# Four cross-attention layers and a feed-forward on one core: other job orders at the layer starts and in the wide slots, and unread TensorE products in idle stretches

### What does this kernel compute?

```python
# L0: layer norms, attention (narrow), residual, then the feed-forward
q, c = ln(x) @ wq + bq, ln(ctx)
x = x + softmax(q @ (c @ wk + bk).T / 4) @ (c @ wv + bv) @ wo + bo
x = x + gelu(ln(x) @ w1 + b1) @ w2 + b2
# L1: wide; rms norm of x, raw context, no scale
x = x + softmax((rms(x) @ wq) @ (ctx @ wk).T) @ (ctx @ wv) @ wo
# L2: wide; rotary embedding of q and k, mask, layer norm of the sum
x = ln(x + softmax(mask(rope(x @ Wq) / 8 @ rope(ctx @ Wk).T)) @ (ctx @ Wv) @ Wo)
# L3: narrow, as L0 with its own weights and without the feed-forward
```

### What does the change do?

It does five things.

- The load of L2's weights is issued after the load of context 1 in the wide block, and no longer ahead of it.
- In the narrow layers' FIRST the jobs stand in another order, K(1, 0) moves into the first slot, and the two stores of the kept context move among the strip transfers.
- In the wide slots the job V stands ahead of the job R at two places, weight splits stand ahead of the middle jobs, and the last step of L2's layer norm moves from slot 3 of one element to slot 1 of the next.
- `keep_busy` issues 128x128 products of the identity into a PSUM bank that nobody reads at that time: at L0's start, at the ends of L0 and L3, at the start and the end of the feed-forward, and at the start and the end of the wide block.
- Nothing of the result's arithmetic changes.

```diff
+        def keep_busy(dst, n):
+            for _ in range(n):
+                nc.tensor.matmul(dst[:, 0:128], ident, CON[:, 0:128], start=True, stop=True)
...
 # narrow layers: jobs
                 if q == 0:
+                    if s == 0:
+                        b_.append(("K", 1, 0))
...
-            FIRST = ([("W", 0, 0)] + ctx0 + [("W", 0, 1), ("K", 0, 0), ("K", 0, 1), ("X", 0, 0)] + [("Q", 0, t) for t in range(4)]
-                     + [("V", 0, 0), ("V", 0, 1)] + ctx1 + [("K", 1, 0)])
-            lead = len(ctx0) + 5
+            FIRST = ([("W", 0, 0)] + ctx0 + [("K", 0, 0), ("X", 0, 0), ("K", 0, 1), ("W", 0, 1)] + [("Q", 0, t) for t in range(4)]
+                     + ctx1 + [("V", 0, 0), ("V", 0, 1)])
+            lead = len(ctx0) + 1
...
 # narrow layers, SyncE
                     strips(0, 0)
-                    strips(0, 1)
                     if first:
                         sp.wait_ge(Z["c_normed"], 2)
                         load_context(sp, 3, CS[1], s_c[1])
+                    strips(0, 1)
+                    if first:
+                        keep(0)
                     strips(1, 0)
                     if first:
-                        keep(0)
                         keep(1)
...
 # narrow layers, TensorE
+                        keep_busy(PSB[:, 3, :], 6)
-                    for key in FIRST:
+                    for n, key in enumerate(FIRST):
                         job(key)
+                        if first and n in (0, KE):
+                            keep_busy(PSB[:, 3, :], 4 if n == 0 else 2)
...
                         for key in b_:
                             job(key)
+                        if (B - 1, 1) <= (s, q) <= (B, 2):
+                            keep_busy(begin(("P" if q == 0 else jobs_at(s, q + 1)[0][0][0], s - 1, 0) if q < 3 else ("O", s - 1, 0)), 4)
+                    keep_busy(PSB[:, 3, :], 9 if first else 0)
...
 # feed-forward, TensorE
+                    keep_busy(PSB[:, 3, :], 12)
                     for k in range(KE):
                         turn(0, k)
+                    keep_busy(PSB[:, 3, :], 7)
                     for u, i, t in stream():
...
+                    keep_busy(PSB[:, 3, :], 8)
...
 # wide layers: jobs
+                if d == 0 and 0 < s < NS:
+                    mid.append(("V", s, 2))
                 if d == 0 and s > 0:
                     mid.append(("R", s - 1, 1))
-                if d == 0 and 0 < s < NS:
-                    mid.append(("V", s, 2))
                 if d == 1 and s > 0:
                     mid.append(("O", s - 1, 0))
+                if d < 3 and s < NS:
+                    mid.append(("V", s, 3 + d))
                 if d == 2 and s < NS:
                     mid.append(("R", s, 0))
-                if d < 3 and s < NS:
-                    mid.append(("V", s, 3 + d))
...
 # wide layers, SyncE
-                    sp.wait_ge(Z["w_low"], 7)
-                    load_weights(sp, "L2")
                     for s in range(NS):
                         if s + 1 < NS:
                             sp.wait_ge(Z["c_low"], KE * (s + 1))
                             load_turned_context(sp, s + 1)
+                        if s == 0:
+                            sp.wait_ge(Z["w_low"], 7)
+                            load_weights(sp, "L2")
...
 # wide layers, TensorE
+                    keep_busy(PSB[:, 0, :], 9)
                     pe.wait_ge(Z["padded"], 1)
                     for key in FIRST:
                         job(key)
...
+                        if s == NS:
+                            keep_busy(PSB[:, 0, :], 4 if d == 0 else 14)
...
 # wide layers, VectorE (the splits move likewise on ScalarE)
+                        if d == 1 and B + 2 <= s <= NS:
+                            post(s - 2)
...
+                        for c in CHUNKS_AT.get((s, d), ()):
+                            split_low(c)
                         for key in mid:
                             job(key)
...
-                            if d == 3:
-                                post(s - 1)
...
-                        for c in CHUNKS_AT.get((s, d), ()):
-                            split_low(c)
```

More of the change, by code:

```diff
@@ L634, in _ @@
                     double(0)
-                    for key in FIRST[:lead - 3]:
+                    for key in FIRST[:lead]:
                         job(key)
                     split_high(2)
-                    for key in FIRST[lead - 3:lead]:
+                    for key in FIRST[lead:lead + 4]:
                         job(key)
                     split_high(1)
-                    for key in FIRST[lead:]:
+                    for key in FIRST[lead + 4:]:
                         job(key)
@@ L823, in _ @@
                     x_moments(2)
-                    for key in FIRST[lead:lead + 4]:
+                    for key in FIRST[lead + 4:]:
                         job(key)
@@ L829, in _ @@
                         context_moments(2)
-                    for key in FIRST[lead + 4:]:
-                        job(key)
                     x_norm(2)
@@ L1578, in _ @@
                                 context_high(s + 2, k)
+                        for c in CHUNKS_AT.get((s, d), ()):
+                            split_high(c)
                         for key in mid:
@@ L1584, in _ @@
                             job(key)
-                        for c in CHUNKS_AT.get((s, d), ()):
-                            split_high(c)
                 @block.vector
@@ L1792, in _ @@
                             job(key)
-                        if B < s < NS:
-                            if d == 2:
-                                post_stats(s - 1)
-                            if d == 3:
-                                post(s - 1)
+                        if B < s < NS and d == 2:
+                            post_stats(s - 1)
                         if s % 2 and s + 3 < B:
```

### What did one profiled run look like?

One profiled execution on the slowest core, in us unless ns is written; L12 is line 12 of the kernel. 1 busy time (PEld: TensorE's weight loads), 2 busy tenths in 40 slices (PEclk: granted clock), 3 DMA queues, 4 the chain that ended last, 5 costly groups with the idle time before them and its releaser, 6 DMA issues. The chain is left out here.

```text
span 2076.5 us, 49737 instructions
## 1 busy us (share of the span) xinstructions
PE 1940.1 (93%) x18664; PEld 1669.4 (80%) x18664; DVE 1383.3 (67%) x2711; ACT 1290.3 (62%) x3125; POOL 602.2 (29%) x740
## 2 busy tenths in 40 slices
PE   6899997988999999999999999999999998899997
PEld 5777775986888888888888888888888877777776
DVE  5777875554555545555577888888878874677774
ACT  3677775655556555555666666666666653677775
POOL 3223230000000000000047766866776751000000
PEclk9999998999999999999999999999999998999998
DMA  5544442102000000000001000000000001434441
GB/s 163 154 129 141 135 127 80 62 23 83 8 16 9 10 14 8 16 9 9 15 2 52 10 16 10 10 13 14 10 10 17 2 1 54 124 114 130 128 130 54
DMA packets 72853, 109.56 MB, mean 53 GB/s; under 512 B 7052, under 2 KB 62508, under 8 KB 72620
## 3 DMA queue, kind: packets, MB, share of 16 engines
q1 hardware_dynamic: 72332, 105.88, 16.9%
q10 hardware_dynamic: 288, 0.51, 0.1%
HBM read 69.18 MB, written 37.19 MB: 51 GB/s over the span
## 5 line engine op out<-in xcount | busy, mean ns | idle before, releaser
L1533 ACT ACTIVATE wide_P<-PS,MX 100x361 f32<-100x361 f32 x512 | 280.8, 562 | 178.6 <-DVE MX L1660 178.6
L623 ACT ACTIVATE L_P<-PS,MX 100x361 f32<-100x361 f32 x512 | 252.7, 565 | 121.5 <-DVE MX L753 121.3
L753 DVE TENSOR_REDUCE MX<-PS 100x2 f32<-100x722 f32 x256 | 219.9, 901 | 49.3 <-PE PS L509 49.0
L1660 DVE TENSOR_REDUCE MX<-PS 100x2 f32<-100x722 f32 x256 | 221.3, 901 | 26.7 <-PE PS L1401 26.3
L521 PE MATMUL PP<-CON,L_P 100*128 100x100 f32 x1536 | 185.9, 259 | 25.8 <-DVE L_PT L760 17.0
L521 PEld LDWEIGHTS PP<-CON,L_P 100*128 100x128 f32 x1536 | 153.2, 145 | 47.7 <-ACT L_P L623 33.4
L1408 PEld LDWEIGHTS PS<-CON,wide_P 100*128 100x128 f32 x1536 | 159.7, 140 | 24.1 <-ACT wide_P L1533 3.0
L1408 PE MATMUL PS<-CON,wide_P 100*128 100x100 f32 x1536 | 175.5, 249 | 1.4 <-ACT wide_P L1533 1.2
L1856 POOL TENSOR_TENSOR wide_AC<-wide_T,wide_COSM 128x362 f32<-128x362 f32 x128 | 130.0, 1016 | 154.2 <-ACT wide_T L1482 148.6
L1507 ACT ACTIVATE wide_V<-PJ 128x512 f32<-128x512 f32 (+1 forms) x126 | 75.3, 598 | 145.2 <-PE PJ L1321 143.3
L1421 PEld LDWEIGHTS PP<-wide_PT,wide_V 128*64 128x64 f32 (+1 forms) x3072 | 136.0, 136 | 32.5 <-issue 32.5
(11 more groups left out here) (242 smaller groups left out, 5369.5 us busy)
## 6 DMA issues: line engine op xcount, KB each, us to landing
strips<-L_KS SPq DMA_DIRECT2D x256, 90.5 KB
L_KA<-strips SPq DMA_DIRECT2D x64, 362.0 KB, 3.1
C<-ctx_t SPq DMA_DIRECT2D x32, 361.0 KB, 3.1
kept<-L_CTH SPq DMA_DIRECT2D x16, 361.0 KB, 4.6
kept<-L_CTL SPq DMA_DIRECT2D x16, 361.0 KB, 5.5
L_CTH<-kept SPq DMA_DIRECT2D x16, 361.0 KB, 4.2
L_CTL<-kept SPq DMA_DIRECT2D x16, 361.0 KB, 5.2
C<-in_ctx SPq DMA_DIRECT2D x8, 256.0 KB, 3.4
```

Of the source, the lines that this page charges most:

```text
L623: nc.scalar.activation(P[:, (4 * g + j) % 8, 0:SK], PSB[0:SQ, j, 0:SK], ACT.Exp, bias=MX[:, s % 2, 4 * q + j:4 * q + j + 1], scale=1.0).th ...
L753: nc.vector.tensor_reduce(MX[:, s % 2, 4 * q + 2 * i:4 * q + 2 * i + 2], PSB[0:SQ, 2 * i:2 * i + 2, 0:SK], AX.X, ALU.max, negate=True).the ...
L1533: nc.scalar.activation(P[:, (2 * g + i) % 4, 0:SK], score_bank(g, i)[0:SQ, 0:SK], ACT.Exp, bias=MX[:, s % 2, h:h + 1], scale=1.0, accum_ou ...
L1660: nc.vector.tensor_reduce(MX[:, s % 2, 2 * p:2 * p + 2], PSB[0:SQ, 2 * (g % 2):2 * (g % 2) + 2, 0:SK], AX.X, ALU.max, negate=True).then_in ...
```

### How long did it take before?

| what | before |
|---|---|
| median time, us | 2072.18 |
| the profiled execution's own time, us | 2078.45 |
| its span, us | 2076.5 |
| TensorE busy, us (share) | 1940.1 (93%) |
| VectorE busy, us (share) | 1383.3 (67%) |
| ScalarE busy, us (share) | 1290.3 (62%) |
| mean granted TensorE clock, share of full | 0.975 |

### What happened to the run time?

Run time went down by 1.0%.

The changed kernel takes 2053.03 us (median of four runs, 2047.98 to 2054.23); the kernel before took 2073.21 us beside it (2070.36 to 2076.41). The ratio is 0.9898, with a 95% interval of 0.9875 to 0.9921: 1.0% faster, or 16 to 26 us.

What follows compares the result with a forecast made beforehand. TensorE was taken to set the pace in the wide layers, leaving only edge waits and slow clock to win. 10 (L1's load order) + 13 (clock and orders) + 1 (wide slots) = 24 us, so 2072 - 24 = 2048 us, range 2034 to 2062.

Steps and rivals of the forecast that it cites:

- edges' clock and orders: At layer starts and ends: fillers keep the clock up and new orders help, about 16 us, of which 13 were taken.
- the wide slots: In the wide layers' slots: reordering jobs can win little, 1 us, as the longest wait is 11.2 us in all.
- the order of two loads at L1's start: At L1's start: loading context 1 first removes about 8 us of TensorE's 9.51 us wait, plus 2 of low clock: 10 us.
- the time at half clock would come back: If the clock stays up: 2.6 us at the feed-forward's start, 2.5 at L1's start, 2.7 at L3's start.
- a filler in front of a wait delays little: Where fillers stand before waits: each costs about 0.28 us of TensorE time, so it should delay little.
- L0's start with its new order: At the start of narrow layer L0: an estimated gain of 4 us, counted within the clock and orders.
- The way to the other side: In the wide slots: V ahead of R and later layer norm delay 128 slots by 0.4 us, ending at 2099; slower 0.04.

### Why the time fell as forecast, and where the sum's terms were off

The forecast was 2048 us with a range of 2034 to 2062, and the kernel takes 2053.03 us: 20 us faster than the 2073.21 of before, where 24 were forecast. That the total came out so near is luck: two errors largely cancel. The edges' clock and orders were forecast too high by 7 us or more, and the wide slots too low by about 7 to 12.

**The main cause: the order of two loads at L1's start.** In the kernel before, the load of context 1 stood in SyncE's queue behind the load of L2's 3 MB of weights, whose first use comes about 500 us later. That load waits until the buffer of L1's raw weights is free, 22.6 us up to 472.99, and the context waited with it. It was issued at 474.4 us, ScalarE could begin on it 9.6 us later, and TensorE stood idle for 9.51 us before the keys of element 1. The change issues it at 455.2 us, and the idle time is 0.92. With this order alone put back, the stretch from L0's last output projection to the wide block's first went from 165.9 to 176.9 us, which is the kernel before to 0.1 us, and the whole took 2067.05 us (median of ten), the only one of the put-back kernels whose time is clearly apart from the changed kernel's. The forecast put this term at 10 us (8 of wait and 2 of clock); it measured 11.0, of which 8.6 are the wait. This step was right in its mechanism, but two things in it were not: it took two merged issues of a context for one that lasts until 485.9 us, and it named only the transfers in front and not the queue's wait for the buffer, which delayed the issue; of the 9.51 us about 6.5 are the transfers and 3 the late issue, by an estimate that lets the load land 3.1 us after its issue, the profile's median for such a load, in place of 9.6. The Trainium skill, "DMA: Bandwidth & Descriptors", section "Two DMAs through the same engine are not ordered", states that within one queue of an engine the descriptors start in order, though pipelined; the trace is in line with it, as the context could be used only 9.6 us after its issue behind the weights.

**The clock and the orders at the edges: forecast 13 us, measured at most about 5.** The forecast said that filler products would keep the clock up, and that the time at half clock would come back. The first half is true: in 356 to 366, 366 to 376 and 450 to 460 us the granted clock was 1.00, 0.83 and 1.00 with fillers, and 0.58, 0.74 and 0.67 without. The second is not true of the whole: without any filler the stretch from L0's last output projection to the wide block's first took 166.4 us in place of 165.9. The higher clock gave about 2.7 us there, and the fillers took 2.2 back. The step that failed is that a filler in front of a wait delays little. The fillers behind L0's last projection stand ahead of the end of L0's program, which every engine waits for, so the feed-forward's first turn came 9.0 us after that projection and not 7.5; from the feed-forward's last turn to the wide block's first product it was 6.4 and not 5.7. Nor does a filler cost 0.28 us, the time of a turning product: it took 0.49 us at the lower level of the clock and 0.24 at the upper. Without fillers the whole took 2057.62 us, 4.6 more, but the intervals of the two kernels overlap, so a gain from the fillers is not shown. Most of the 4.6 us lies at L3's start, in one profile each (72.2 against 67.2 us). That is weak too: over the kernels with fillers the stretch varied from 66.3 to 70.8, and the kernel before, without them, has 69.8.

**L0's start with its new order: forecast 4 us, no gain seen.** L0's first output projection came later (84.9 us against 80.6, and 79.7 with the old order put back), and L0's last at the same time on average (356.0 us in five profiles against 356.1 in two). With the old order at both narrow layers' starts the whole took 2054.45 us, not told apart from the changed kernel. SyncE's chain of stores and loads ends last there: VectorE waited 9.16 us for a context load issued at 64.8 us, where it had waited 1.17 for one issued at 62.8. Earlier work on the other engines only lengthens such a wait.

**The wide slots: forecast 1 us, measured 12.5 in one pair of profiles.** This is the step that missed most. The forecast held that TensorE is nearly always busy in the wide layers, took the single longest row of waits, 11.2 us, as what could be won at most, and then took a tenth of it. The block's 31 gaps from one element's output projection to the next element's went from 1202.0 to 1189.5 us; in three other kernels with the same wide slots it was 1190.5 to 1194.4, so the gain is 7.6 to 12.5 us by the number of slow-clock stretches. Three things were not seen. First, the change from L1 to L2 was one gap of 46.3 us that went to 41.5. With the splits of L2's weights and the last step of its layer norm put back it was 44.6, with the layer norm alone 41.6, so about 3 us of the 4.8 are the splits: in the kernel before TensorE waited 1.49 us there for VectorE to finish the low halves of L2's weights, and in the changed kernel it did not. Second, L1's 14 gaps became 4.8 us shorter, though in all but the last of them TensorE is never shown idle for more than 0.23 us at a time: putting the value projection V ahead of R, the turn of the repeated inverses, gives 3.3 of it, a pair of elements taking 75.6 in place of 76.1 us. Behind R a product of V had waited for its bank, 0.74 us from the one's start to the other's where it is 0.29 now. A busy TensorE was no proof that nothing was to be won. Third, a pair of L2's elements went from 81.3 to 80.1 us, 0.4 by the layer norm's place and 0.8 by V ahead of R; seven pairs make about 8 us, of which three slow-clock stretches took 4.5 back. Put back alone, V ahead of R cost 2.7 us of the block and the other two moves 3.1, together 5.8 of the 12.5. Of the missing 6.7 us 4.5 are slow stretches, which were gone in both kernels; the rest stays open, as no kernel had all three moves put back and nothing else. All this is read from stages, in one profile each; the whole kernels (2053.44, 2055.95, and 2052.84 us with the layer norm alone) are not told apart from the changed one.

**The way to the other side** was that the new slot orders delay a bank in each slot. It did not happen: the waits for ScalarE's copies of the rotated keys, 14.8 us from 1125 to 1680 us, were gone, and waits at the scores grew in their place from 2.9 to 12.4.

### What carries over to other kernels?

Look in the load queue for a small load that is needed at once behind a large one that is needed late, and for what the large one waits for; its worth is the idle time in front of the consumer, and here moving the large load behind the small one gave nearly all of it. Read what a reordering can win from the spacing of a job that recurs in every iteration, not from the longest row of waits: a busy engine with no wait above 0.23 us still gave 0.5 us per pair. Fillers in front of the end of a program section delay the engines that meet there; here that took back most of what the higher clock gave. Where stages differ by a few slow-clock stretches, count these before crediting a change.

### What did the runs show of the hardware?

In otherwise dense work, waits of TensorE of 1.6 to 1.7 us were sometimes followed by the lower level of its clock, and sometimes not. In the changed kernel each pair of L2's elements had one wait at the scores, of 1.6 to 1.7 us in six cases and 2.5 in one; three of the seven were followed by a stretch at the lower level (granted 0.83 over ten us), and such an element took 42.7 in place of 41.2 us. In the same kernel with L2's weights ahead of context 1 it was six of seven, with the narrow layers' old order five, and with no fillers three. Where the waits were 0.9 to 1.2 us (with V behind R, with the layer norm back, and with splits and layer norm back) it was none of six in each of the three kernels; the one slow stretch there followed a wait of 2.6. In the kernel before, six waits of 1.5 us were followed by none. So a few tenths of a microsecond at one place went with 1.5 us more or less at the next.

The granted clock shown for the first stretch of a profile is not always to be trusted. Windows of the same length at L0's start, the kernel before and then the changed one:

```profile
12.00:22.00 10.00, 9.52 (x39) 8.86 (x40) 5.91 (x18) 2.73 (x5) 5.95 (x8) 1.00 0.74 177
```

```profile
12.00:22.00 10.00, 8.40 (x33) 7.72 (x33) 5.38 (x14) 4.24 (x9) 7.17 (x8) 0.51 0.75 177
```

One says 1.00 and the other 0.51, yet the same products of 362 columns start 0.30 us apart in both timelines, first the kernel before, then the changed one:

```profile
19.20 0.51 PE L369 MATMUL PJ<-L_CTH,L_WH 128*128 128x362 f32 x1
19.50 0.50 PE L369 MATMUL PJ<-L_CTL,L_WH 128*128 128x362 f32 x1
```

```profile
19.24 0.51 PE L377 MATMUL PJ<-L_CTL,L_WH 128*128 128x362 f32 x1
19.54 0.51 PE L377 MATMUL PJ<-L_CTH,L_WL 128*128 128x362 f32 x1
```

At 480 us, with 1.00 granted, such products of the changed kernel start 0.16 to 0.17 us apart, so both ran at the lower level here. In the kernel before the first record of the clock stands at 22.5 us; the 1.00 is what is shown ahead of it. The changed kernel's timeline from its first work on:

```profile
5.33 2.93 PE L89 MATMUL PS<-CON 128*128 128x128 f32 x12 [5.33 <-POOL L_CTL L903]
8.05 2.19 PE L402 MATMUL PJ<-VEC,W_RAW 128*128 128x1 f32 x16
10.10 1.14 PE L89 MATMUL PS<-CON 128*128 128x128 f32 x8
12.60 1.47 PE L410 MATMUL PJ<-CON,L_CN 128*128 128x128 f32 x6 [1.35 <-POOL L_CN L885]
```

The six fillers at 5.33 us took 2.93 us for their twelve entries, the twelve at 361.59 us 2.92 for twenty-four: the first ones ran at the lower level. The Trainium skill, "TensorE: Matmul & The Clock Gate", section "What's actually happening", states that the lower rate is the default and activity releases it; the two rates of the fillers agree with that. It did not help L0, since the recorded clock fell again at 12.2 us, in the idle 1.35 us behind the sixteen one-column products of the biases and four fillers, and stayed low until 36.1.
